# Exchanges of several wires in one instruction, and the last output bias on VectorE, in a quantile graph network

### Which function is being tuned?

```
h = relu(layernorm(x))
adj_d = dilate(adj with self loops, mask)      # drops some neighbours of nodes with more than 10
sv = sort(h of the valid neighbours)           # per node and channel
pos = tau * (m - 1); lo, hi = floor(pos), ceil(pos)
agg = sum over tau of wt * (sv[lo] * (1 - frac) + sv[hi] * frac)
out = x + (relu((h + agg) @ W1 + b1) @ W2 + b2) * mask
```

### What was edited?

The networks are given as tables, one for each number of slots. A table has the wires' number of spare places, the place of each rank at the end, and the layers. One entry (m, c, first, second, low, high) stands for m x c exchanges: their operands and results lie at places in arithmetic progression, so that one instruction with a strided access pattern makes all their minima, and one all their maxima. `None` in place of high means that no maximum is needed. Beside it, several scratch tiles move into the space of `top_hot`, the bias is loaded once and broadcast over the partitions, and in the last group the bias is added into `xr` by VectorE ahead of the last stage in place of a matmul.

```diff
-NETWORKS = {
-    5: [(0, 3), (1, 4), (0, 2), (1, 3), (0, 1), (2, 4), (1, 2), (3, 4), (2, 3)],
...
+EXCHANGES = {
+    14: (7, [21, 17, 1, 16, 7, 18, 10, 14, 3, 15, 5, 20], [
+        [(7, 1, (8, 1, 0), (0, 1, 0), (15, 1, 0), (0, 1, 0))],
+        [(3, 2, (0, 1, 15), (4, 1, 15), (8, 1, 4), (4, 1, 15)),
+         (1, 1, (7, 0, 0), (18, 0, 0), (11, 0, 0), (7, 0, 0))],
+        [(3, 1, (19, 1, 0), (8, 1, 0), (0, 1, 0), (19, 1, 0)),
+         (1, 1, (3, 0, 0), (7, 0, 0), (15, 0, 0), (7, 0, 0))],
...
+    7: (4, [1, 4, 8, 3, 7, 2, 6], [
+        [(2, 2, (4, 1, 2), (0, 1, 2), (8, 1, 2), (0, 1, 2))],
+        [(2, 2, (0, 1, 8), (2, 1, 8), (4, 2, 1), (2, 1, 8))],
+        [(2, 1, (10, 1, 0), (4, 2, 0), (8, 1, 0), (4, 2, 0))],
+        [(2, 2, (3, 1, 4), (2, 4, 3), (0, 10, 1), (2, 4, 3))],
+        [(2, 1, (0, 5, 0), (9, 1, 0), (7, 1, 0), (9, 1, 0))],
+        [(3, 1, (6, 1, 0), (9, 1, 0), (2, 1, 0), (6, 1, 0))]]),
...
+    2: (1, [0, 3, 1], [
+        [(1, 1, (2, 0, 0), (0, 0, 0), (3, 0, 0), (2, 0, 0))],
+        [(1, 1, (1, 0, 0), (3, 0, 0), (0, 0, 0), (1, 0, 0))],
+        [(1, 1, (1, 0, 0), (2, 0, 0), (3, 0, 0), (1, 0, 0))]]),
 }
...
                 for depth, layer in enumerate(layers):
                     if last:
                         dve.wait_ge(*last)
                     mins = []
-                    for sa, sb_, mn, mx in layer:
-                        if mn is not None:
-                            mins.append(note(nc.vector.tensor_tensor(G[:, mn, :, :], G[:, sa, :, :], G[:, sb_, :, :],
-                                                                     ALU.min)))
-                            last = mins[-1]
-                        else:
-                            mins.append(None)
-                    for j, (sa, sb_, mn, mx) in enumerate(layer):
-                        if mx is not None:
-                            if mins[j]:
-                                dve.wait_ge(*mins[j])
-                            last = note(nc.vector.tensor_tensor(G[:, mx, :, :], G[:, sa, :, :], G[:, sb_, :, :],
-                                                                ALU.max), sorted_ready if (depth, j) == ends else None)
+                    for m, c, first, second, low, high in layer:
+                        mins.append(low and note(nc.vector.tensor_tensor(
+                            at(m, c, low), at(m, c, first), at(m, c, second), ALU.min)))
+                    last = [m for m in mins if m][-1]
+                    highs = [j for j, (*_, high) in enumerate(layer) if high]
+                    for j in highs:
+                        m, c, first, second, low, high = layer[j]
+                        if mins[j]:
+                            dve.wait_ge(*mins[j])
+                        ends = (depth, j) == (len(layers) - 1, highs[-1])
+                        last = note(nc.vector.tensor_tensor(at(m, c, high), at(m, c, first), at(m, c, second), ALU.max),
+                                    sorted_ready if ends else None)
...
+                def at(m, c, places_):
+                    a, step_i, step_j = places_
+                    flat = G.rearrange("p s t c -> p (s t c)")
+                    return bass.AP(flat.tensor, flat[:, a * size:].offset,
+                                   [flat.ap[0], [step_j * size, c], [step_i * size, m], [1, size]])
...
+            def bias_late(b):
+                n = finish_order.index(b)
+                dve.wait_ge(xr_in[n % NY], 16 * (n // NY + 1))
+                for t in range(T):
+                    last = note(nc.vector.scalar_tensor_tensor(xr[:, n % NY, t, :], b2s[:, :],
+                                                               mask[:, b * T + t:b * T + t + 1], xr[:, n % NY, t, :],
+                                                               ALU.mult, ALU.add))
+                return last
...
             for b in GROUPS[LATE]:
+                biased = bias_late(b)
+            dve.wait_ge(*biased)
+            for b in GROUPS[LATE]:
                 for half in range(2):
                     finish_half(b, half)
...
-            def to_y(j, bank):
+            def to_y(j, bank, biased=True):
                 pe.wait_ge(hidden_out, j + 1)
                 y = bank[:, 0:HT * C]
-                nc.tensor.matmul(y, ones_f[0:1, :], b2s[:, :], start=True, stop=False, skip_group_check=True)
+                if biased:
+                    nc.tensor.matmul(y, ones_f[0:1, :], b2s[0:1, :].unsqueeze(1).to_broadcast([1, HT, C]),
+                                     start=True, stop=False, skip_group_check=True)
                 for i in range(HT):
                     last = nc.tensor.matmul(y[:, i * C:(i + 1) * C], h1_sb[:, j % 2, i * P:(i + 1) * P], w2s[:, :],
-                                            start=False, stop=i == HT - 1, skip_group_check=True)
+                                            start=not biased, stop=i == HT - 1, skip_group_check=True)
```

More of the change, by code:

```diff
@@ L34, in top_rank, with network_steps @@
     return -(-3 * (slots - 1) // 4)
[L37 to L70, removed]
+def network_steps(slots):
+    _, where, layers = EXCHANGES[slots]
+    assert len(where) == top_rank(slots + 1) + 1
+    return layers, where
 def quantile_gnn(nc, x, adj, nodemask, W1, b1, W2, b2, out):
@@ L101, in quantile_gnn @@
     RW = R_H + C
-    CLASSES = [(0, 1, 14, 3), (0, 1, 8, 3), (1, 1, 7, 2), (2, 2, 5, 2), (5, 2, 3, 2), (4, 1, 4, 2), (7, 1, 2, 1)]
+    CLASSES = [(0, 1, 14), (0, 1, 8), (1, 1, 7), (2, 2, 5), (5, 2, 3), (4, 1, 4), (7, 1, 2)]
     LOW, HIGH = 0, 1
@@ L117, in class_shape @@
     def class_shape(g, k):
-        r0, nt, slots, spares = CLASSES[k]
-        return slots, spares, 1 if k in (LOW, HIGH) else nt * len(GROUPS[g])
+        r0, nt, slots = CLASSES[k]
+        return slots, EXCHANGES[slots][0], 1 if k in (LOW, HIGH) else nt * len(GROUPS[g])
     def rows_of(i, k):
@@ L126, in pieces @@
     def pieces(k, i):
-        r0, nt, _, _ = CLASSES[k]
+        r0, nt, _ = CLASSES[k]
         if k in (LOW, HIGH):
@@ L216, in quantile_gnn @@
         top_hot = sb("top_hot", [P, FOLD, T, P], FP16)
+        past_hot = top_hot[:, :, :, :].rearrange("p q t n -> p (q t n)").bitcast(FP32)
+        top_fold = past_hot[:, 0:NF]
+        hit = past_hot[:, NF:NF + T * 2 * TOPS].rearrange("p (t k) -> p t k", t=T)
+        keep = past_hot[:, 2 * NF:2 * NF + T * 3 * SHORT].rearrange("p (t a e) -> p t a e", t=T, a=3)
+        ptmp = past_hot[:, 3 * NF:3 * NF + T * DEG].rearrange("p (t k) -> p t k", t=T)
         recm = sb("recm", [P, 2, T, RW], FP16)
@@ L236, in quantile_gnn @@
         less = sb("less", [P, T, DEG], FP16)
-        ptmp = sb("ptmp", [P, T, DEG], FP32)
         posd = sb("posd", [P, T], FP32)
@@ L249, in quantile_gnn @@
         top_cand = sb("top_cand", [P, 2, FOLD * LIST], FP32)
-        top_fold = sb("top_fold", [P, NF], FP32)
         top_list = sb("top_list", [P, 4, LIST], FP32)
@@ L256, in quantile_gnn @@
         spread = sb("spread", [P, 3, TOPS], FP32)
-        hit = sb("hit", [P, T, 2 * TOPS], FP32)
         kill = sb("kill", [P, T, 3], FP32)
@@ L260, in quantile_gnn @@
         ksum = sb("ksum", [P, T], FP32)
-        keep = sb("keep", [P, T, 3, SHORT], FP32)
         kept = sb("kept", [P, T, SHORT], FP32)
@@ L295, in quantile_gnn @@
         w2s = sb("w2s", [H, C], FP32)
-        b2s = sb("b2s", [1, HT * C], FP32)
+        b2s = sb("b2s", [P, C], FP32)
         mask8 = sb("mask8", [NT, P], mybir.dt.uint8)
@@ L432, in quantile_gnn @@
         g_passed = sem("g_passed")
-        SMALL = 16 * (5 + HT)
+        SMALL = 16 * 6
         FOLD_CONSTS, CONSTS = FOLD + 1, FOLD + 5
@@ L507, in _ @@
             sp.dma_start(w2s[:, :], W2).then_inc(small_in, 16)
-            for i in range(HT):
-                sp.dma_start(b2s[:, i * C:(i + 1) * C], b2.rearrange("(a c) -> a c", a=1)).then_inc(small_in, 16)
+            sp.dma_start(b2s[:, :], b2.partition_broadcast(P)).then_inc(small_in, 16)
             sp.wait_ge(pads_made, 1)
@@ L621, in gather @@
             def gather(g, k, i):
-                r0, nt, slots, _ = CLASSES[k]
+                r0, nt, slots = CLASSES[k]
                 for t in range(1 if i is None else nt):
@@ L896, in sort_class @@
                 dve.wait_ge(self_in, GROUPS[g][-1] + 1)
-                layers, _ = network_steps(slots + 1, spares)
+                layers, _ = network_steps(slots)
                 last = None
-                ends = [(i, j) for i, layer in enumerate(layers) for j, (_, _, _, mx) in enumerate(layer)
-                        if mx is not None][-1]
+                size = n * C
+                def at(m, c, places_):
[3 more added lines that the diff above has]
+                                   [flat.ap[0], [step_j * size, c], [step_i * size, m], [1, size]])
                 for depth, layer in enumerate(layers):
@@ L904, in sort_class @@
                     mins = []
-                    for sa, sb_, mn, mx in layer:
-                        if mn is not None:
```

(28 more changed lines are left out.)

### What did one profiled run look like?

How to read it: one execution, slowest core, us unless ns; L and a number is a source line. 1 busy time by engine, 2 the same in 40 slices (tenths; PEclk the granted TensorE clock), 3 DMA queues, 4 the chain that set the end, 5 groups by cost and what they waited for, 6 DMA issues and landing times.

```text
span 537.9 us, 10226 instructions
## 1 busy us (share of the span) xinstructions
PE 360.6 (67%) x3041; PEld 231.8 (43%) x3041; DVE 448.2 (83%) x2047; ACT 280.0 (52%) x887; POOL 355.2 (66%) x357
## 2 busy tenths in 40 slices
PE   2593768769044477683859768575759967887786
PEld 0271444537033246353324536435224833475433
DVE  4676999998999968799999959898999999999402
ACT  5836666676323478565414876620132882375541
POOL 5004777777777777777787777777787777774000
PEclk9996695969655678757859868968678578966998
DMA  8993766666511116577412214531112411123001
GB/s 265 304 311 119 219 173 192 183 177 189 138 25 27 24 24 206 168 211 196 90 19 43 46 25 104 144 63 27 24 19 45 84 24 25 33 52 56 1 1 43
DMA packets 56227, 55.36 MB, mean 103 GB/s; under 512 B 40936, under 2 KB 42856, under 8 KB 56168
## 3 DMA queue, kind: packets, MB, share of 16 engines
q1 hardware_dynamic: 29288, 39.96, 23.7%
q0 software_dynamic: 10240, 10.51, 12.1%
q10 hardware_dynamic: 16640, 4.20, 3.5%
HBM read 48.34 MB, written 6.29 MB: 102 GB/s over the span
## 4 chain that ended last, share of the span: by engine, by line
DVE 50%; PE 32%; ACT 10%; issue 5%; SPq 1%; DMA 1%; DVEq 0%; ACTq 0%
DVE arena L907 13%; DVE arena L916 10%; PE ps L1428 8%; DVE onehot L696 6%; PE ps L1368 6%; PE ps L1446 3%; ACT parts L1246 3%; ACT arena L1228 3%; PE ps L1406 3%; ACT signs L1132 2%; PE ps L1469 2%; PE ps L1455 1%; PE ps L1462 1%; PE ps L1435 1%; DVE top_hot L763 1%
## 5 line engine op out<-in xcount | busy, mean ns | idle before, releaser
L631 POOL DMA_INDIRECT arena<-table,nidx x232 | 246.5, 1062 | 108.1 <-issue 70.1
L631 POOL DMA_INDIRECT arena<-table,ntop x88 | 101.0, 1148 | 27.3 <-issue 27.3
L907 DVE TENSOR_TENSOR arena<-arena 128x64 f32<-128x64 f32 (+2 forms) x516 | 112.3, 264 | 6.7
L1428 PE MATMUL ps<-arena,ident 128*128 128x64 f32 (+2 forms) x336 | 79.8, 415 | 51.5 <-ACT arena L1224 27.0
L916 DVE TENSOR_TENSOR arena<-arena 128x64 f32<-128x64 f32 (+2 forms) x484 | 104.8, 260 | 1.2
L1428 PEld LDWEIGHTS ps<-arena,ident 128*128 128x128 f32 x336 | 64.0, 275 | 66.6 <-ACT arena L1228 29.3
L1132 ACT ACTIVATE signs<-adj_ring,below 128x1024 f16<-128x1024 f32 x64 | 72.9, 1144 | 6.2 <-DMA adj_ring<-in_adj 6.0
L1228 ACT ACTIVATE arena<-arena,wgt 128x64 f32<-128x64 f32 x256 | 62.5, 335 | 19.1 <-DVE arena L916 19.1
L1446 PE MATMUL ps<-onehot,parts 128*128 128x512 f16 x112 | 37.9, 506 | 31.0 <-DVE onehot L696 15.4
L1368 PE MATMUL ps<-signs,top_hot 128*128 128x256 f16 x256 | 44.5, 357 | 0.0
L1356 PE MATMUL ps<-signs,eyes 128*128 128x512 f16 x128 | 42.2, 463 | 0.0
(11 more groups left out here) (179 smaller groups left out, 570.1 us busy)
## 6 DMA issues: line engine op xcount, KB each, us to landing
adj_ring<-in_adj SPq DMA_DIRECT2D x64, 512.0 KB
arena<-table,nidx POOLq DMA_INDIRECT x232, 2.6
table<-xh ACTq DMA_DIRECT2D x8, 256.0 KB, 2.7
h_rows<-xh ACTq DMA_DIRECT2D x8, 256.0 KB, 3.4
xr<-in_x SPq DMA_DIRECT2D x8, 256.0 KB
out<-yb SPq DMA_DIRECT2D x6, 256.0 KB, 2.8
arena<-table,ntop POOLq DMA_INDIRECT x88, 2.6
out<-yb SPq DMA_DIRECT2D x4, 128.0 KB, 2.2
```

Of the source, the lines that this page charges most:

```text
L631: pool.indirect_dma_start(out=to, out_offset=None, in_=tables[g][0:last + 1, :], in_offset=bass.IndirectOffsetOnAxis(ap=idx, axis=0), boun ...
L907: mins.append(note(nc.vector.tensor_tensor(G[:, mn, :, :], G[:, sa, :, :], G[:, sb_, :, :], ALU.min)))
L1428: last = nc.tensor.matmul(bank[:, fill:fill + n, :], ident[:, :], G[:, where[r], :, :], start=first and r == 0, stop=False, skip_group_che ...
```

### How fast was the old version?

| | before |
|---|---|
| measured time, median of 3 | 541.96 us (539.07 to 542.46) |
| profiled execution, its own time | 539.93 us |
| its span | 537.9 us |
| VectorE busy | 448.2 us (83%), 2047 instructions |
| GpSimd busy | 355.2 us (66%), 357 instructions |
| TensorE busy | 360.6 us (67%) |
| ScalarE busy | 280.0 us (52%) |
| minima (line 907) | 516, 112.3 us, idle before them 6.7 us |
| maxima (line 916) | 484, 104.8 us, idle before them 1.2 us |
| first and last minimum | start at 137.6 and 502.8 us |
| bias matmuls of the last group on the chain of waits (line 1467) | 4 times 0.62 us, between 524.29 and 531.72 us |
| chain of waits by engine | DVE 50%, PE 32%, ACT 10%, issue 5% |

### Faster or slower?

Run time went down by 3.7%.

The changed kernel takes 520.42 us (median of 4 runs, 519.10 to 523.82) against 541.55 us before: ratio 0.9626, 95% interval 0.9565 to 0.9688. It is 3.7% faster, about 20 us. The profiled execution took 519.1 us.

The account below looks back on a forecast made before the run. VectorE paces the kernel beside GpSimd's gathers, which then bound the end: last sum near 499.5, plus 19, less 2.5 gives 516 us of span; 2 to 4 more as measured time gives 519 us, range 511 to 529.

Parts of the forecast that it names:

- What a saved instruction is worth: VectorE's exchanges: 0.15 us plus 1.05 ns a column per instruction, so 556 fewer give back about 85 us.
- 83% busy: VectorE from 137 to 503 us: said to pace the kernel, 83% busy and hardly idle between exchanges.
- VectorE would run ahead of the gathers and wait: Last group: VectorE, now ahead, waits for gathers landing near 493.5 us, then sorts the last class in 2 us.
- the last gather set the end: Kernel's end: gathers land near 493.5 us, last class's sum ends near 499.5, then 19 us less 2.5 remain.
- The gathers themselves: GpSimd's 320 gathers: no wait left to lose, so they still end near 491.5 us.
- The bias: Last group: four bias matmuls of 0.62 us leave the chain, 2.5 us less; VectorE gets 16 instructions of about 0.2 us.
- the prediction's other side: VectorE's sort waiting for its last gather delays next lists, GpSimd runs dry: near 545 us; slower by over 1% 0.02.
- Strided patterns: VectorE's joined exchanges: multi-stride instructions might run slower per column, part of the slower case near 545 us.

### Why was the prediction right in its time and wrong in two of its steps?

**The main cause.** The kernel is faster because VectorE issues 444 exchange instructions in place of 1000. With the joined instructions split again and all else kept (the new networks, the moved scratch tiles, the bias on VectorE), the kernel took 542.6 us, 1.0012 of before (0.9982 to 1.0042), against 520.4 us. So it isn't the new networks, and at most to a small part the bias: put alone into the old kernel it gave a ratio of 0.9977 (0.9941 to 1.0012).

**What a saved instruction is worth: mis-sized by a factor of more than two.** The prediction divided the mean duration of one into 0.15 us fixed and 1.05 ns a column, and so gave VectorE 85 us back over the four groups. But neighbouring instructions overlap. The timeline of VectorE before the change:

```profile
440.78 0.48 DVE L907 TENSOR_TENSOR arena<-arena 128x64 f32<-128x64 f32 x3
441.18 0.48 DVE L916 TENSOR_TENSOR arena<-arena 128x64 f32<-128x64 f32 x3
```

Each lasts 220 ns, but three of them are done and the next three begin after 0.40 us: 133 ns each, of which 64 columns at 1.05 ns are 67. So, by this estimate, an instruction in a row costs 66 ns beside its columns. The sort of the first group, by the window that holds it (us, VectorE busy and its instructions, clock, DMA), before and after:

```profile
137.50:192.70 55.20, 53.03 (x263) 0.53 0.21 39
```

```profile
137.50:183.60 46.10, 43.97 (x124) 0.57 0.21 40
```

139 instructions less are 9.06 us less, 65 ns each. For the four groups that is 36 us, not 85. (The prediction's 83% busy, too, is VectorE's share of the whole span; from 137 to 503 us it was busy 334.5 of 366 us, 91%.) "Minimize op *count*, not sems" is the advice of the Trainium skill, VectorE: DVE Perf Modes, section Rules for kernel authors; by these windows the trace agrees as to the count, at 65 ns an instruction.

**How much reaches the end.** Three groups at 9.06 us are 27.2 us; 21.2 of them are there when the third sort ends. The rest went into new waits: 2.7 and 1.8 us in which VectorE waits for ScalarE's half of the previous group's result, and small losses around the lists. The fourth group's share is lost whole: VectorE waits 17.0 us for gathers there. That VectorE would run ahead of the gathers and wait was predicted, and it held; but only in the last group, and it didn't set the end.

**What sets the end: the wrong one of two near limits.** The prediction let the last gather set the end: landed at 493.5 us, summed by 499.5, then 19 us less 2.5. The sum of the last class ended at 501.27 (500.33 + 0.94). But with eight gathers taken away, so that the last one started 9.45 us earlier, the kernel took 518.5 in place of 520.4 us, with overlapping intervals, and the span shrank by 1.1 us. The kernel before had shown it already: its last sort ended at 503.46 us and TensorE began that class's sum only at 518.00, 14.5 us later, so it was not the gather that it waited for. (The gathers themselves were forecast to end near 491.5 us, as before; the last one ended at 493.79.) The end is set by TensorE and ScalarE, which hand the work of the last two groups to and fro from the moment the third group is summed; the chain of waits of the changed kernel runs through these two there and through no gather. TensorE's windows before the change (from turning back the first and the second graph of the third group, and from the last group's sums to the end):

```profile
448.69:463.48 14.79, 12.95 (x73) 0.91 0.14 24
463.48:477.62 14.14, 12.11 (x73) 0.91 0.26 43
477.62:537.90 60.28, 46.88 (x238) 0.84 0.15 29
```

The same three after it:

```profile
427.62:443.05 15.43, 13.59 (x73) 0.83 0.14 23
443.05:459.07 16.02, 13.99 (x73) 0.82 0.21 38
459.07:517.30 58.23, 44.86 (x230) 0.82 0.20 39
```

The whole tail takes 89.2 us before and 89.7 after: it is rigid, and only its start moved, by 21.07 us. Within it the last stretch is 2.05 us shorter, about the four bias matmuls (4 times 0.62 = 2.5); the two before it are 2.5 us longer for the same 73 matmuls each, at a granted clock of 0.83 and 0.82 in place of 0.91. So -21.07 + 2.52 - 2.05 = -20.60 us. That the gather limit gave nearly the same number, 516 us of span against 517.3, is luck: the two limits happen to lie close together. ScalarE has weighed the last class, whose last gathers VectorE had waited for, at 499.95 us, and TensorE begins its sum at 500.33:

```profile
498.42 1.53 ACT L1268 ACTIVATE arena<-arena,wgt 128x64 f32<-128x64 f32 x6
```

So later gathers do cost time. With the bias matmuls put back the last gather started 1.3 us later, and the chain of waits already went through the gathers. With single exchanges in the last group alone it started 8.5 us later, and the kernel took 527.3 us, 6.9 more; a lower clock and 7.6 us more of VectorE's work are in its trace too, so the 6.9 us aren't the gathers' alone. The 85 us did not enter the predicted time, and so did not spoil it: 36 were enough to bring VectorE to the gathers.

**The bias.** Forecast at 2.5 us off the chain; measured alone as a ratio of 0.9977 (-3.2 to +0.7 us), and 2.05 us in the last stretch of the changed kernel. It fits, though by the time it can't be told from nothing, and with the exchanges split in all groups the bias on VectorE showed no gain either (1.0012, 0.9982 to 1.0042). With the matmuls put back into the changed kernel the time rose by 5.7 us; about 1.6 of them lie outside the span, for a reason that stays open, and that trace has a lower clock near its end, so it doesn't size the bias.

**Slower, as the prediction's other side had it.** A sort that waits for its last gather would hold up the next lists and leave GpSimd dry. That did not come: GpSimd's only long wait is the same 37.6 us as before, and the sorts of the first three groups met no gather wait of over 1 us. Strided patterns cost next to nothing either (428 ns for 256 columns; 421 before).

### What carries over to other kernels?

The price of a short instruction is the distance between starts in a row of them, not its mean duration, which counts the overlap twice. Ask of an engine that will run ahead not only what it must wait for next, but whether the engines behind it already run without a stop: then only the moment at which they can begin counts. And where two streams end within 2 us of each other, a sum by one of them can give the right time for the wrong reason; a run that takes work from one alone tells.

### What did the runs show of the hardware that was not expected?

**Long rows of VectorE instructions slow GpSimd's gathers.** In the run with single exchanges in the last group, six of nine gathers beside VectorE's rows of up to 7 minima or maxima without a wait took 1.3 to 2.3 us in place of 1.0; with the same instructions in rows of 3 they took 1.0 us. That is 2.9 us over the nine gathers. A row of eight 16-bit comparisons of 1024 columns, 3.2 us long, can hold one gather for all its length: 3.15 and 3.73 us in the run with long rows, 3.54 at 378.68 us in the changed kernel; but beside such a row at 416.45 us in the changed kernel the gathers took 1.17 and 1.68. What decides it was not tried. The last gather started at 501.2 us with the long rows and at 495.5 with the short ones, and both effects are in that difference. With single exchanges in all groups GpSimd was busy 377.0 us against 358.0. In the changed kernel, with 1 to 3 longer instructions in a row, they stay at 1.0 us during the sort of the class with 14 slots but for one of 1.22 us. The Trainium skill, GPSIMD Engine Reference, section Key points, has GpSimd share its interfaces to the on-chip memory with VectorE and names instructions with two inputs there, as these are, as a cause of contention. The traces agree in that gathers beside long rows of such instructions took longer; they add that the rows' length matters, since the same instructions in rows of 3 left the gathers at 1.0 us.

**TensorE's clock fell in some tails and not in others.** With the bias back in the matmuls it was granted 0.52 between 500 and 510 us, in the changed kernel 1.00. From 480 to 495 us TensorE had been busy 12.02 us at 1.00 in both; in the 5 us after that it was busy 3.57 us at 0.94 in the one and 3.83 us at 1.00 in the other. In the 10 us at the low clock it got through 25 matmuls in place of 43. The stretch from the last group's sums to the end was 8.1 us longer in that trace, and the four matmuls account for 2.5 of them at the full clock. What decides the clock was not tried. The three traces with a low clock there are those of the slowest of four executions, and that of the changed kernel is one of its fastest; so differences of a few microseconds between variants of this kernel, taken from one trace each, can come from it.
